# LSTM layer with residual, one core: when x's second chunk is loaded and prepared, and where the last pieces of Wx are split

**Profiler page.** One profiled execution on the slowest core, in us unless ns is written; L12 is line 12 of the kernel. 1 busy time (PEld: TensorE's weight loads), 2 busy tenths in 40 slices (PEclk: granted clock), 3 DMA queues, 4 the chain that ended last, 5 costly groups with the idle time before them and its releaser, 6 DMA issues.

```text
span 698.8 us, 30284 instructions
## 1 busy us (share of the span) xinstructions
PE 690.5 (99%) x12265; PEld 324.1 (46%) x12265; DVE 503.4 (72%) x1865; ACT 325.7 (47%) x860; POOL 13.5 (2%) x40
## 2 busy tenths in 40 slices
PE   8999999999999999999999999999999999999996
PEld 2333444444444444444444444444444444444443
DVE  3889877777677777777776777777767777777664
ACT  5777444444443444544444444444344354444442
POOL 0000000000000000000000000000000000000000
PEclk9999999999999999999999999999999999999999
DMA  8611111011111011111001111101111101111100
GB/s 322 250 31 38 48 46 30 23 38 45 45 45 38 22 30 45 45 45 43 25 22 45 45 45 45 30 25 35 45 45 45 40 22 28 45 30 31 31 15 17
DMA packets 56869, 33.91 MB, mean 49 GB/s; under 512 B 6417, under 2 KB 55697, under 8 KB 55953
## 3 DMA queue, kind: packets, MB, share of 16 engines
q1 hardware_dynamic: 56464, 33.48, 17.1%
q10 hardware_dynamic: 386, 0.17, 0.1%
HBM read 25.24 MB, written 8.39 MB: 48 GB/s over the span
## 4 chain that ended last, share of the span: by engine, by line
PE 95%; DVE 3%; DMA 1%; ACT 1%; issue 0%; ACTq 0%; DVEq 0%
PE gates L656 45%; PE gates L663 44%; PE gates L677 3%; PE gates L670 2%; DMA x_raw<-in_x_dram 1%; DVE wh_part L424 1%; ACT tc L345 0%; ACT if_act L336 0%; DVE fc L546 0%; DVE ig L548 0%; DVE c L552 0%; DVE h_full L560 0%; DVE hT_full L564 0%; DVE out_buf L590 0%; DVE x_first L617 0%
## 5 line engine op out<-in xcount | busy, mean ns | idle before, releaser
L656 PE MATMUL gates<-wx_part,x_part 128*32 128x512 f16 x5952 | 342.7, 379 | 0.0
L663 PE MATMUL gates<-wh_part,hT 128*32 128x512 f16 x5760 | 331.9, 379 | 0.7 <-DVE hT L572 0.4
L656 PEld LDWEIGHTS gates<-wx_part,x_part 128*32 128x32 f16 x5952 | 160.1, 97 | 164.0 <-issue 4.3
L663 PEld LDWEIGHTS gates<-wh_part,hT 128*32 128x32 f16 x5760 | 146.5, 97 | 165.9 <-DVE hT L572 35.1
L336 ACT ACTIVATE if_act<-gates,unscale 128x256 f32<-128x256 f32 x128 | 60.5, 473 | 329.1 <-PE gates L663 317.5
L546 DVE TENSOR_TENSOR fc<-if_act,c 128x128 f32<-128x128 f32 x128 | 37.4, 292 | 123.5 <-ACT if_act L336 123.5
L568 DVE SCALAR_TENSOR_TENSOR h_part<-tc,h_scale,o_act 128x64 f16<-128x64 f32 x240 | 63.9, 266 | 30.1 <-ACT tc L345 29.8
L325 ACT ACTIVATE gates<-bias_units,seed_scale 128x512 f32<-128x512 f32 x124 | 83.2, 671 | 0.0
L345 ACT ACTIVATE tc<-c 128x64 f32<-128x64 f32 x256 | 59.9, 308 | 30.5 <-DVE c L552 30.5
L572 DVE STREAM_TRANSPOSE hT<-h_part 128x64 f16<-128x64 f16 x240 | 58.9, 245 | 8.3
L340 ACT ACTIVATE o_act<-gates,unscale 128x128 f32<-128x128 f32 x128 | 62.9, 492 | 0.0
(11 more groups left out here) (67 smaller groups left out, 188.4 us busy)
## 6 DMA issues: line engine op xcount, KB each, us to landing
x_res<-in_x_dram SPq DMA_DIRECT2D x128, 64.0 KB, 1.9
x_raw<-in_x_dram SPq DMA_DIRECT2D x126, 64.0 KB, 1.9
out_dram<-out_buf SPq DMA_DIRECT2D x124, 64.0 KB, 1.6
wx_raw<-in_L_cond_Wx_dram SPq DMA_DIRECT2D x4, 1024.0 KB, 8.6
wh_raw<-in_L_cond_Wh_dram SPq DMA_DIRECT2D x3, 1024.0 KB, 14.0
wh_raw<-in_L_cond_Wh_dram SPq DMA_DIRECT2D x2, 512.0 KB, 17.2
out_dram<-out_buf SPq DMA_DIRECT2D x4, 48.0 KB, 1.7
x_raw<-in_x_dram ACTq DMA_DIRECT2D x2, 64.0 KB, 3.7
```

Of the source, the lines that this page charges most:

```text
L656: last = nc.tensor.matmul(gates[Q * j:Q * j + Q, s % PB, :], x_part[:, a, s % CH, m, :], unit_block(wx_part, b, m, j), start=False, stop=F ...
L663: last = nc.tensor.matmul(gates[Q * j:Q * j + Q, s % PB, :], hT[:, s % 2, a, m, :], unit_block(wh_part, b, m, j), start=False, stop=stop, ...
```

**Starting point.**

| what | before |
|---|---|
| median of 3 runs | 700.03 us (699.89 to 701.37) |
| profiled execution: its own time / its span | 700.57 us / 698.8 us |
| TensorE busy | 690.5 us, 99% of the span |
| VectorE / ScalarE busy | 503.4 us (72%) / 325.7 us (47%) |
| mean granted TensorE clock | 0.998 |
| chain that ended last | TensorE 95%, VectorE 3%, DMA 1%, ScalarE 1% |
| TensorE without a gap | 8.21 to 28.69 us, up to the end of step 0's recurrent product |
| parts 1, 2, 3 of Wx seen by ScalarE, their first reader | 10.40, 14.11, 16.71 us |
| Wx's scale written | 19.15 us |
| maximum of x's chunk 1 (L431) | 11.61 us, takes 0.69 us |
| `x_scales` of chunk 1 (L450 to L416) | 19.38 to 20.22 us |
| `first_hi` on ScalarE (L304) / `first_lo` on VectorE (L461) | 0.70 us / 0.75 us |
| high part q = 7 of Wx on ScalarE (L298) | 31.06 us, takes 1.13 us |
| step 0's seed of step 4 on ScalarE (L325) | 30.45 us, takes 0.67 us |
| step 1's recurrent product ends (L677) | 34.74 us |
| step 4's x product (L656, 48 matmuls) | 34.74 to 37.33 us |

**Computes.**

```python
def _L0_cond_ref(x, h0, Wx, Wh, b):
    xW = jnp.einsum('ntd,dg->ntg', x, Wx) + b
    def step(carry, xw_t):
        prev_h, prev_c = carry
        a = xw_t + prev_h @ Wh
        i = jax.nn.sigmoid(a[:, :Hdim])
        f = jax.nn.sigmoid(a[:, Hdim:2 * Hdim])
        o = jax.nn.sigmoid(a[:, 2 * Hdim:3 * Hdim])
        g = jnp.tanh(a[:, 3 * Hdim:])
        next_c = f * prev_c + i * g
        next_h = o * jnp.tanh(next_c)
        return ((next_h, next_c), next_h)
    c0 = jnp.zeros_like(h0)
    _, hs = jax.lax.scan(step, (h0, c0), jnp.swapaxes(xW, 0, 1))
    return jnp.swapaxes(hs, 0, 1)

x = x + _L0_cond_ref(x, cond_1024, L0_cond_Wx, L0_cond_Wh, L0_cond_b)
```

**Modification.** The loads of x's chunk 1 are issued behind the last of Wh instead of between the second and third part of Wx. Its maximum and its turn (`x_max_of`, `x_turn_of`) stand behind the low halves of Wx, of which seven instead of five now stand ahead of step 0. Its scale, its high part and its low part (`x_scales`, `first_hi`, `first_lo`) move into step 0. In step 0 ScalarE's sum over Wh (`weight_sum`) now stands ahead of `first_hi` and of the last high half of Wx. The first residual load waits for the second half of Wh's last part instead of the first.

```diff
@@ sync
             for m in range(M):
                 sp.dma_start(wx_raw[:, m, :], wx_rows[m, :, :]).then_inc(wx_in[m], 16)
-                if m == 1:
-                    load_x(0, 1)
                 if m == 2:
@@
             for e in range(2):
                 sp.dma_start(wh_raw[:, M - 1, HALF * e:HALF * e + HALF],
                              wh_rows[M - 1, :, HALF * e:HALF * e + HALF]).then_inc(wh_last[e], 16)
-            sp.wait_ge(wh_last[0], 16)
+            load_x(0, 1)
+            sp.wait_ge(wh_last[1], 16)
             load_residual(0, 0)
-            sp.wait_ge(wh_last[1], 16)
@@ gpsimd
-            x_top_of(0, 1)
             pool.wait_ge(wx_max_ready, 1)
             top_of(wx_top[:, :], wx_max1[:, :], wx_top_ready)
+            x_top_of(0, 1)
@@ scalar, step
                 seed(i, s + PB)
-                if known(i) and now == 0:
-                    weight_hi(wx_raw, wx_part, wx_scale, 2 * M - 1, wx_hi_ready)
                 if known(i) and now < 2:
                     weight_sum(wh_raw, wh_part, now, 0, G * H, wh_max[:, now:now + 1], wh_sums_ready)
+                if known(i) and now == 0:
+                    first_hi()
+                    weight_hi(wx_raw, wx_part, wx_scale, 2 * M - 1, wx_hi_ready)
@@ scalar, ahead of step 0
             for q in range(2 * M - 1):
                 weight_hi(wx_raw, wx_part, wx_scale, q, wx_hi_ready)
-                if q == 1:
-                    first_hi()
@@ vector, first_jobs
                 if s == 0:
-                    for q in (5, 6, 7):
-                        weight_lo(wx_raw, wx_part, wx_scale, q, wx_hi_ready, wx_lo_ready)
+                    x_scales(0, 1)
+                    first_lo()
+                    weight_lo(wx_raw, wx_part, wx_scale, 7, wx_hi_ready, wx_lo_ready)
@@ vector, ahead of step 0
             weight_top(wx_raw, 0, 0, G * H, wx_max[:, 0:1])
-            x_max_of(0, 1)
-            x_turn_of(0, 1)
@@
-            x_scales(0, 1)
-            for q in range(5):
+            for q in range(7):
                 weight_lo(wx_raw, wx_part, wx_scale, q, wx_hi_ready, wx_lo_ready)
-                if q == 1:
-                    first_lo()
+            x_max_of(0, 1)
+            x_turn_of(0, 1)
```

**Forecast.** TensorE, gapless from 8.21 us to step 2's recurrent product at 37.35, was taken as the bound. Step 1's delay of 3.4 us, step 0's 0.3 included, reaches the end whole: 703.4 us, range 702.3 to 704.5.

**Effect.** Change in run time: +0.49%.

| what | before | after |
|---|---|---|
| median of 6 runs | 700.12 us (699.89 to 701.37) | 703.54 us (703.38 to 704.79) |
| profiled execution: its own time / its span | 700.57 / 698.8 us | 704.70 / 702.8 us |

After over before is 1.0049 (95% interval 1.0039 to 1.0059): slower by 3.4 us. The six times after fall in two groups, 703.38 to 703.56 (four) and 704.70 and 704.79 (two); the profiled execution is one of the upper group.

What follows compares the result with a forecast made beforehand.

Steps and rivals of the forecast that it cites:

- Weights without x's chunk in front: Ahead of step 0: removing the chunk's load brings Wx's scale about 1.1 us forward, to 18.05; low halves end at 27.8.
- Step 0 starts 0.3 us later: VectorE's first product of step 0: maximum and turn end near 29.6 against 29.28, using up the idle 2.18 us.
- The chain in step 0: In step 0: scale, seed, sum, high parts, last low half in series; VectorE starts step 1 3.4 us later.
- Step 2's recurrent product at 40.75: On TensorE, behind step 4's x product done near 40.0: starts near 40.75 instead of 37.35.
- Nothing is given back later: Behind step 2's recurrent product: order unchanged, no TensorE gap until 59 us, so the whole 3.4 us reaches the end.
- The rival: VectorE-bound steps, 59 to 75 us, absorb the delay; only step 0's 0.3 us remain, 700.3 us; chance of same 0.05.
- The total: Whole kernel: 703.4 us, slower by 0.5%; chance of slower 0.93.

**Why the prediction was right.**

The forecast was 703.4 us, slower by 3.4; measured were 703.54 us against 700.12, slower by 3.4.

**Main cause.** Moving the scale of x's second chunk into step 0 put work in series that had been done beforehand. ScalarE works in order, and its seed of step 4 waits for that scale; so it sat idle for 2.27 us, then did the seed, the sum over Wh, x's high part and Wx's last high half, and only then could VectorE make the last low half and start step 1, at 38.49 us instead of 35.59. With the sum over Wh alone moved ahead of the waiting seed, the idle time fell to 0.43 us and the kernel took 701.50 us beside 700.20 of the kernel before: 2.0 of the 3.4 us came back from a reordering that removes no work. With the sum left behind the seed but put behind the two high parts instead, as before the change, the kernel took 702.94 us: 0.6 us came back. The Trainium skill, Perfetto Trace Analysis, section "Tensor Engine Instruction (MATMUL, LD_WEIGHTS)", calls the queues of ScalarE and VectorE strict FIFO. The trace agrees: ScalarE stood idle for 2.27 us with a sum over Wh right behind the seed, and with that sum moved ahead it ran inside this stretch.

**Weights without x's chunk in front: right, and larger than said.** The forecast took 1.1 us from the gaps between the loads; Wx's high parts started 1.66 us earlier (17.53 against 19.19), and the low halves ended at 27.25 instead of 27.8. Of the 1.66 us, 0.69 show already at the part of Wx issued ahead of the chunk (9.71 against 10.40), where the gaps between the parts couldn't show them. With the chunk loaded early again, and only prepared late, the low halves ended at 28.94, VectorE started step 0 1.01 us later, and the kernel took 705.62 us; the rest of the 2.1 us above 703.54 is the lower clock told below, which all four of its runs met.

**Step 0 starts 0.3 us later: right in sum, by other parts.** It was 0.24 us (29.52 against 29.28). The half microsecond won on the low halves went into a wait of 0.59 us for the chunk itself, which now lands behind all of Wh. This start depends on that landing: in the profiles of the changed kernel, of the one with the sum ahead of the seed and of the one with fillers, the maximum of the chunk began at 27.84, 27.41 and 28.10 us. The forecast also read TensorE as gapless up to step 2 and took it for what sets this start. Before the change it did set it: step 0's recurrent product ended at 28.69, and VectorE waited 2.18 us for the gate made from it (from there to 31.10 TensorE had only fillers and a wait of 0.28 us). In the changed kernel's profile that product ended at 27.64 and the gate was ready at 28.24, while VectorE was at the chunk's maximum and turn until 29.59. So the preparation placed ahead of step 0 held it up by 1.28 us, which the forecast's comparison with 29.28 doesn't show. No run put it elsewhere, so what it costs in all isn't shown. Nor is it shown that the change made that product end earlier: until about 13.2 us before, and 10.6 in the changed kernel, TensorE's groups of four weight loads came about 0.85 us apart instead of 0.43, in both with a granted clock of 1.00 on record.

**The chain in step 0: right in its order, up to half a microsecond too long.** Said and measured: scale of x 33.2 and 32.95; ScalarE done 37.7 and 37.25; step 1 on VectorE 39.0 and 38.49; step 4's x product starts 37.4 and 37.17.

**Step 2's recurrent product at 40.75: right for most executions, missed for the profiled one.** With the gap filled by products on zeros it started at 40.51 and the kernel took 703.53 us. In the profiled execution of the changed kernel TensorE came out of its gap of 2.31 us, the granted clock stood at 0.50 (1.2 GHz) from about 37.8 to 41.2 us, the x product took 4.46 us instead of 2.59, and the recurrent product started at 41.45. The forecast had a gap at this place and charged nothing for the clock behind it. From step 1's start on VectorE to this product it was 1.76 us before and with the zeros, and 2.96 here, so the clock cost 1.2 us. By the times it is in the two slower of six runs (704.70, the profiled one, and 704.79, against 703.38 to 703.56), and it doesn't move the median. The Trainium skill, TensorE: Matmul & The Clock Gate, section "What's actually happening", says that the clock follows how busy the engine has lately been; on that the traces agree, with 0.50 behind the gap and 1.00 with the fillers in it. But the same gap isn't always followed by the fall: two of the six runs had a mean granted clock of 1.000.

**Nothing is given back later: right.** The rival was that the steps bound by VectorE absorb the delay. In the profiles step 2's recurrent product was 3.16 us later with fillers (40.51 against 37.35) and step 8's 3.15 us (78.27 against 75.12). In all six profiles the time left from step 2's recurrent product to the end of the run was 663.2 to 663.4 us.

**The total: closer than its parts, in part by luck.** The 3.4 us were counted against a trace of the kernel before whose own time, 700.57 us, is 0.45 above the median of 700.12. With the 663.2 us behind it, that median means step 2's recurrent product near 36.9 and not 37.35, and the changed kernel's 703.54 means 40.3 and not 40.75 (both estimates). Both ends of the difference were about 0.4 us late, and the errors cancel.

**What stays open.** With the sum ahead of the seed 1.3 us of the loss remain (701.50 against 700.20). The profiles show 0.58 us at step 2's recurrent product (37.93 against 37.35): step 0 began 0.19 us earlier than before, and the way from it to that product was 0.77 us longer (8.84 against 8.07), with scale, seed, high parts and low parts still in series. Another 0.20 us lie behind that product, and 0.52 are the distance of the two profiled executions from their medians (700.57 against 700.20, 701.35 against 701.50). No run took the series apart altogether, or the maximum and turn from ahead of step 0. With the sum placed last the kernel took 702.94 us where 702.3 had been worked out from the rows; the traces show 0.78 us saved there and the medians 0.6, and the rest isn't settled. The later wait of the residual's load was not tried alone; in the changed kernel's profile VectorE read the residual at 31.82 without idle time.

**What to carry to other kernels.**

When a producer is moved later, look up each consumer that waits for it in an engine's list, and count all that stands behind that consumer: here a seed whose x product started only 4 us later (32.99 and 37.17) held back a sum that was ready, and with it all that stood behind the sum. Put ready work ahead of the instruction that waits, rather than behind it. Price the move where two engines hand to each other in turns, since their idle times add up there, and treat a gap of the matmul engine as a possible loss of clock besides.

**What the runs showed of the hardware.**

- A gap of TensorE of 2.31 us was followed by 3.4 us at a granted clock of 0.50 in the two profiles with such a gap. The fall came 0.6 us after work resumed in the changed kernel (37.17 and about 37.8) and as work resumed with the chunk loaded early (38.19 and about 38.15). It isn't met each time: by the times in two of six runs of the one, two of the others having a mean granted clock of 1.000, and in all four of the other, with means of 0.995 to 0.997. With 40 products on zeros in the gap the clock stayed at 1.00, and behind the gap of 1.42 us ahead of step 1's recurrent product it stayed at 1.00 in the changed kernel too.
- The 256 KB of x's chunk, loaded in 64 KB pieces between Wx's second and third part, held the last of Wx back by 1.66 us (16.71 against 15.05 us), more than the 0.66 us that 256 KB take at the roughly 400 GB/s seen around them (an estimate). Part of it, 0.69 us, shows already at the part of Wx issued before the chunk (10.40 against 9.71), so the chunk's packets did not simply follow behind it. With the chunk's load alone put back into the changed kernel, the two parts came at 10.36 and 16.74 us again.
- At the start, TensorE's float32 products ran with their groups of four weight loads about 0.85 us apart and then 0.43, and the granted clock on record was 1.00 in both stretches. The slow pace lasted until about 13.2 us before, 10.6 in the changed kernel and 14.3 with the chunk loaded early.
